# Routed-expert tiles: row loads seven tiles ahead in eight buffers, output stores moved from the GpSimd queue to the SyncE queue

## The edit

The number of row buffers goes from 4 to 8 (with four more semaphores), so POOL now issues seven fetches ahead of the loop and `fetch(i + 7)` in round i. POOL no longer waits for `y_ready` and no longer issues the stores. The stores go to SP as `keep`: behind the weight load of tile i, SP waits for `y_ready` of tile i - 4 and issues the store of tile i - 4; the last four stores stand behind the loop. The weight buffers (4), the output buffers (3) and the programs of PE, ACT and DVE are as they were.

```diff
-    XS, WS, YS, GS = 4, 4, 3, 8
+    XS, WS, YS, GS = 8, 4, 3, 8
...
+            def keep(sp, i):
+                sp.wait_ge(y_ready, i + 1)
+                sp.dma_start(made_rows[i * P:(i + 1) * P, :], y[:, i % YS, :]).then_inc(kept[i % YS], 16)
 
             @block.sync
             def _(sp):
...
                         sp.wait_ge(down_ready, i - WS + 1)
                     sp.dma_start(w[i % WS][:, :], d["L0_ffn_w"][bass.ds(e, 1)].rearrange("o p n -> (o p) n")
                                  ).then_inc(w_in[i % WS], 16)
+                    if i >= WS:
+                        keep(sp, i - WS)
+                for i in range(TILES - WS, TILES):
+                    keep(sp, i)
...
                 for i in range(TILES):
                     if i + XS - 1 < TILES:
                         fetch(i + XS - 1)
-                    pool.wait_ge(y_ready, i + 1)
-                    nc.gpsimd.dma_start(made_rows[i * P:(i + 1) * P, :], y[:, i % YS, :]).then_inc(kept[i % YS], 16)
```

More of the change, by code:

```diff
@@ L1049, in _ @@
                 nc.vector.tensor_copy(table[:, :], ps[0:1, 2, 0:P])
-        names = ["placed", "rows_a", "rows_b", "rows_c", "rows_d", "w_a", "w_b", "w_c", "w_d", "turned", "rows_copied",
+        names = ["placed", "rows_a", "rows_b", "rows_c", "rows_d", "rows_e", "rows_f", "rows_g",
+                 "rows_h", "w_a", "w_b", "w_c", "w_d", "turned", "rows_copied",
                  "up_ready", "silu_done", "h_ready", "h_turned", "h_copied", "down_ready", "y_ready", "kept_a", "kept_b",
@@ L1055, in routed_experts @@
         with phase(core, *names) as (
-                block, placed, rows_a, rows_b, rows_c, rows_d, w_a, w_b, w_c, w_d, turned, rows_copied, up_ready,
+                block, placed, rows_a, rows_b, rows_c, rows_d, rows_e, rows_f, rows_g, rows_h, w_a, w_b, w_c, w_d, turned, rows_copied, up_ready,
                 silu_done, h_ready, h_turned, h_copied, down_ready, y_ready, kept_a, kept_b, kept_c, share_done, got_a,
                 got_b, got_c, got_d, got_e, got_f, got_g, got_h, added):
-            rows_in, w_in, kept = (rows_a, rows_b, rows_c, rows_d), (w_a, w_b, w_c, w_d), (kept_a, kept_b, kept_c)
+            rows_in = (rows_a, rows_b, rows_c, rows_d, rows_e, rows_f, rows_g, rows_h)
+            w_in, kept = (w_a, w_b, w_c, w_d), (kept_a, kept_b, kept_c)
             got_in = (got_a, got_b, got_c, got_d, got_e, got_f, got_g, got_h)
```

## The program it belongs to

```python
x = x + _L0_ffn_ref(_layernorm(x, axis=-1), gate_w, w_gate, w_up, w_down)

def _L0_ffn_ref(...):           # D = 256, F = 192, E = 64, TOP_K = 8
    ...
    scores = jax.nn.softmax(logits, axis=-1)
    topk_w, topk_ids = jax.lax.top_k(scores, TOP_K)
    topk_w = topk_w / (topk_w.sum(axis=-1, keepdims=True) + 1e-20)
    flat_ids = topk_ids.reshape(-1)
    sort_idx = jnp.argsort(flat_ids)
    sorted_tokens = x[sort_idx // TOP_K]
    group_sizes = jnp.zeros((E,), jnp.int32).at[flat_ids].add(1)
    g = jax.lax.ragged_dot(sorted_tokens, jnp.swapaxes(w_gate, 1, 2), group_sizes)
    u = jax.lax.ragged_dot(sorted_tokens, jnp.swapaxes(w_up, 1, 2), group_sizes)
    h = jax.nn.silu(g) * u
    out = jax.lax.ragged_dot(h, jnp.swapaxes(w_down, 1, 2), group_sizes)
    unsorted = jnp.zeros_like(out).at[sort_idx].set(out)
    y = (unsorted.reshape(B * S, TOP_K, D) * topk_w[..., None]).sum(axis=1)
```

## The kernel as it stood

| what | value |
|---|---|
| median of 3 runs | 7866.71 us (7864.13 to 7872.68) |
| the profiled execution, its own time | 7878.97 us |
| span of the profiled execution | 7877.2 us, 103657 instructions |
| row loads and stores of the 127 tiles | first L1086 at 2030.1 us, last L1094 at 2895.5 us |
| the gathers behind them | L1100 from 2897.8 to 2976.7 us |

### Its profile

The page is one execution under the profiler, slowest core; times in us unless marked ns, Lnnn a source line. Parts: engine busy times, 40 slices in busy tenths (PEclk is TensorE's granted clock), DMA queues, the critical chain, the costliest instruction groups (busy, mean ns, idle before and its releaser), DMA issues. The chain is left out here.

```text
span 7877.2 us, 103657 instructions
## 1 busy us (share of the span) xinstructions
PE 6252.4 (79%) x35500; PEld 3454.2 (44%) x35500; DVE 4250.5 (54%) x8502; ACT 3273.6 (42%) x7854; POOL 1056.6 (13%) x1131
## 2 busy tenths in 40 slices
PE   5889898885466644989899889787787898988887
PEld 3334343332233323445444555433332455556754
DVE  8768786657010112656567323398897544543641
ACT  2556565400111111445445311398898523542121
POOL 4222221022311133000000000211010000001110
PEclk8999998987677767999999899899998777998898
DMA  3323231210344433222221011322221100012100
GB/s 108 93 76 85 75 86 53 96 38 25 119 136 132 135 120 112 83 69 80 72 68 52 29 35 37 110 88 86 83 81 61 37 0 6 0 35 94 48 25 23
DMA packets 281192, 549.50 MB, mean 70 GB/s; under 512 B 29726, under 2 KB 186789, under 8 KB 261909
## 3 DMA queue, kind: packets, MB, share of 16 engines
q1 hardware_dynamic: 262388, 493.46, 20.8%
q0 software_dynamic: 18336, 50.09, 1.7%
HBM read 414.73 MB, written 128.75 MB: 69 GB/s over the span
## 5 line engine op out<-in xcount | busy, mean ns | idle before, releaser
L2411 DVE TENSOR_REDUCE t<-banks 128x1 f32<-128x512 f32 x2048 | 1372.7, 690 | 374.3 <-PE banks L2294 307.7
L2499 ACT ACTIVATE t<-banks 128x1024 f32<-128x1024 f32 x1024 | 1044.2, 1025 | 784.0 <-PE banks L2323 779.2
L2737 ACT ACTIVATE t<-banks,t 128x256 f32<-128x256 f32 x2048 | 939.8, 536 | 66.3 <-DVE t L2674 44.0
L2294 PE MATMUL banks<-t 96*128 96x512 bf16 x2048 | 800.1, 396 | 206.3 <-PEq L66 89.8
L2674 DVE TENSOR_REDUCE t<-banks 128x4 f32<-128x1024 f32 x512 | 622.9, 1217 | 89.2 <-PE banks L2620 50.0
L2340 PE MATMUL banks<-t 128*17 128x256 f32 x8192 | 642.4, 385 | 20.8 <-ACT t L2499 17.6
L2323 PE MATMUL banks<-t 97*128 97x256 bf16 x4096 | 650.4, 273 | 0.0
L2737 ACT ACTIVATION_READ_ACCUMULATOR t<-banks,t 128x1 f32 x2048 | 520.8, 268 | 0.0
L2323 PEld LDWEIGHTS banks<-t 97*128 97x128 bf16 x4096 | 390.3, 98 | 256.5 <-issue 111.8
L1196 DVE TENSOR_TENSOR t<-banks,t 128x192 f32<-128x192 f32 x127 | 45.4, 357 | 842.7 <-ACT t L1177 842.7
L2294 PEld LDWEIGHTS banks<-t 96*128 96x128 bf16 x2048 | 198.9, 97 | 658.3 <-DVE t L2411 336.2
(11 more groups left out here) (424 smaller groups left out, 10499.3 us busy)
## 6 DMA issues: line engine op xcount, KB each, us to landing
t<-in_L_ffn_w SPq DMA_DIRECT2D x127, 640.0 KB, 4.1
scratch_k<-t SPq DMA_DIRECT2D x192, 384.0 KB, 14.4
t<-scratch_k SPq DMA_DIRECT2D x192, 384.0 KB
t<-in_ctxT SPq DMA_DIRECT2D x128, 512.0 KB, 15.4
t<-scratch_k SPq DMA_DIRECT2D x192, 256.0 KB
t<-scratch_k SPq DMA_DIRECT2D x192, 128.0 KB
t<-in_L_ffn_w SPq DMA_DIRECT2D x18, 1024.0 KB
t<-in_c_rope_k SPq DMA_DIRECT2D x32, 512.0 KB, 16.5
```

The costliest lines, as they stand in the source:

```text
L2294: mm = nc.tensor.matmul(ps[:, 4 + g % 2, :], qstack[0:SHIFT, h, t * P:(t + 1) * P], kstack[0:SHIFT, h % 3, kc * KC:(kc + 1) * KC], start=T ...
L2411: nc.vector.tensor_reduce(gm[:, h % 2, g // NK, g % NK:g % NK + 1], ps[:, 4 + g % 2, :], AX.X, ALU.max).then_inc(max_done, 1)
L2499: nc.scalar.activation(p[:, i % 3, :].rearrange("p (b t) -> p b t", b=2), ps[:, 2 * (i % 2):2 * (i % 2) + 2, :], ACT.Exp).then_inc(exp_don ...
L2737: nc.scalar.activation(p[:, i % SL, j * T:(j + 1) * T], ps[:, 2 * (i % 3) + j // 2, (j % 2) * T:(j % 2 + 1) * T], ACT.Exp, bias=nm[:, i % ...
```

## Forecast, written ahead of the run

A circle of waits through row load and output store was taken as the bound. 124 rounds x (6.84 - 3.56) = 406.7 us, less 4 for cold rounds, gives 403: 7866.7 - 403 = 7464 us, range 7445 to 7545.

## Measured

Faster: a run takes 5.1% less time than it did.

The changed kernel runs in 7468.66 us (median of 4 runs, 7463.38 to 7471.0) against 7866.1 us before (4 runs): a ratio of 0.9492, with a 95% interval of 0.9476 to 0.9509, or 397 us less. The forecast was 7464 us in a range of 7445 to 7545. The profiled executions differ by 409.0 us (7877.2 to 7468.2 us of span). From the first row load to the first gather that phase lasted 867.7 us (2030.1 to 2897.8) and lasts 460.5 us now (2024.0 to 2484.5): 407.2 us of it. The rest of the program differs by 2 us.

What follows compares the result with a forecast made beforehand.

Steps and rivals of the forecast that it cites:

- What bounded it: Before the change, no engine or bandwidth was the limit but a circle of waits, 6.84 us per round over 124 rounds.
- The circle of the earlier trace rows: Row load, transposes, `down`, ACT's output copy, POOL's store, next row load: 7.59 us in the round followed.
- What is late next: The remaining circle `down`, `up`, Silu, multiplication, DVE's copy, next `down` would set rounds of 3.56 us.
- two bare rounds of the trace of before: First and last rounds, rows already loaded, `down` waiting for DVE; each place showed 3.56 us.
- The clock: TensorE would run at full clock throughout, but for two rounds at the start, instead of a granted 0.72.
- The rival on it: TensorE's granted clock stays at 0.72: mean round 4.48 us, 293 us saved, 7574 us; chance 0.08.
- The allowance for cold rounds: Two rounds at the start at 5.61 us, taking 4 us off the saving.
- The stores on SP: Moving 127 store issues from POOL to SP's queue would cost between zero and a few us in all.
- The weight loads: On SP, a load landing L after issue forces a round of (L + 0.34)/2; median L 4.1 us gives 2.2 us.
- The one with L = 8.1: Rival: weight loads on SP wait for the whole store ahead; round 4.22 us, 325 us saved, 7542 us; chance 0.08.
- The slower one, with L = 15.4: Rival: SP's loads land as late as in other stages; round 7.87 us, 128 us lost, 7994 us; chance 0.03.
- The bandwidth: DMA engines need 2.8 us per tile, 0.79 of a 3.56 us round, so it fits, with less certain cover.

Runs made afterwards that it cites:

- xs5_pool: The changed kernel with the stores back on POOL and five row buffers in place of eight; 7482.48 us, ratio 0.951 to the kernel before.
- dve_plus: The changed kernel with one more DVE copy per tile, just ahead of the copy that `down` waits for; 7503.48 us, ratio 0.9534 to the kernel before.
- act_plus: The changed kernel with one more ACT copy per tile, just ahead of the output copy; 7469.87 us, ratio 0.9485 to the kernel before.
- swap_ws6: The changed kernel with `up(i)` ahead of `down(i - 2)`, Silu ahead of the output copy, six weight and four row buffers; 7343.78 us, ratio 0.9329 to before.
- xs8_pool: The changed kernel with its eight row buffers but the stores back on POOL; 7460.7 us, ratio 0.9487 to the kernel before.
- ws3: The changed kernel with three weight buffers in place of four; 7546.49 us, ratio 0.9579 to the kernel before.
- ws5: The changed kernel with five weight buffers in place of four; 7460.94 us, ratio 0.9476 to the kernel before.

## Looking back

### Why the prediction was right, point by point

**What bounded it.** Right. The circle of the earlier trace rows was the cause: each half of the change opens it, and with either alone the round falls to 3.56 us. `xs5_pool`, which leaves it closed but over two rounds, stands just above that. One row was misread: of the 405.4 us of the earlier trace rows, 91.6 were the wait for the scatter and had no part in the circle. Nothing in the sum rested on it.

**What is late next.** Right to the hundredth: 3.56 us, which two bare rounds of the trace of before had shown already. `dve_plus` shows that DVE's copy sets this round and `act_plus` that the output copy does not, and with the circle taken apart in `swap_ws6` the round falls to PE's own work.

**The clock.** Right: 1.00 in the steady part, with PE busy for 321.46 of 400 us. The rival on it fell. But this step was partly a bet that came out. In the two stretches of the earlier trace rows about the same busy share had gone with 1.00 once and with 0.85 once, so they could not have settled it, and two single rounds at full clock did not show that 124 in a row would keep it. Nor was the lower clock the main thing that made the old rounds long: the lap of 6.71 us in `xs5_pool` ran with an `up` of 1.46 us, at full clock, so by that one lap the old circle within one round would have taken about 6.7 us (an estimate) at full clock too, and it took 6.84. 0.70 us of idle time in every round did not make the clock fall here. The Trainium skill ("TensorE: Matmul & The Clock Gate", section on PSUM-queue depth-cycling) tells of a kernel in which short idle pieces between groups of matmuls did that; this phase is a case where they do not.

**The allowance for cold rounds**, 4 us, was not needed: 848.1 - 441.5 = 406.6 us is what 3.56 us in all 124 rounds saves. The measured difference of the medians, 397 us, is less than that by some 9 us, the size of the scatter between runs.

**The stores on SP** cost nothing, as forecast: `xs8_pool`, with the stores on POOL, has the same rounds. SP issues the store 0.38 us behind the weight load (2245.40 and 2245.78), less than the 0.8 or so that I had put together. The stores' landing went from 4.0 to 5.5 us and stayed within the three rounds.

**The weight loads** were mis-sized twice, without effect. The landing is 5.5 us in the median, not 4.1; the room of 6.78 us still held it. And the circle was drawn too short, as `ws3` shows: it ends at the next `down`. With the changed kernel's own parts, 1.31 from `down` to issue and 2.59 from `up` to `down`, it is (L + 3.90)/3 for four buffers, not (L + 0.34)/2. At 3.56 us per round both leave the same room, 6.78 us, so the forecast did not suffer; the rivals did. The one with L = 8.1 should have read 4.00 us per round and some 7515 us, not 7542. The slower one, with L = 15.4, should have read 6.43 us, which is less than 6.84: that case would not have been slower at all, and the point from which loads make the change a loss was 16.6 us, not 13.34. The one way in which I let the change lose was thus no loss by its own row. (No run had such loads; these are estimates by the formula.)

**The bandwidth.** 258 GB/s was right, and the busy share of 0.83 near the 0.79 worked out. But "0.79 busy, so it fits, less certainly" took that share for a measure of what is left, and it is only a rough one (below).

### What to carry to other kernels

When no engine is full, look for the circle of waits: follow one buffer from its load to the instruction that lets the next load go, add up the parts, and divide by the rounds that the circle spans. Buffers help only up to the point where that quotient falls under the next circle's; here one more was nearly enough, and taking a foreign wait off the queue did it with none. A sum of parts that meets the measured mean is not yet the explanation: look at the single rounds, as in `xs5_pool`, where most of them had another limit. Rounds at the start or the end of a loop, where the wait in question is not there yet or no more, show the next bound bare and at its price, and a circle must be followed to where it closes: mine on the weight loads stopped one edge short.

### What the runs showed of the hardware that I had not expected

The DMA engines' busy share says only roughly how much more they can carry. It was 0.41 at 134 GB/s, 0.83 at 258 in the changed kernel and 0.99 at 350 GB/s in `swap_ws6`; from the first 327 GB/s would have been the end, from the second 311. The loads' landing did not grow with the throughput either: a median of 5.5 us at 258 GB/s, and in `swap_ws6`:

```profile
t<-in_L_ffn_w SPq DMA_DIRECT2D x113, 640.0 KB, 4.8
```

At the same 3.56 us round, in 2060 to 2400 us, it was 4.3 in `act_plus`, 4.9 in `ws5` and 5.5 in the changed kernel. What sets it among these I did not find out. The Trainium skill ("Perfetto Trace Analysis", on identifying the most-contended engine) says that with 16 DMA engines their occupancy misleads and that HBM utilization should be used instead; here the share misled by 7 to 11% of the 350 GB/s.

POOL paused for 4.62 and 5.61 us in the changed kernel's phase, with nothing in the profile that it waited for, and for 2.46 us once in the kernel before. The cause stays open.
